# A ring of adjacency tiles fetched in pairs

## The edit

The transfers of `panel` now bring two tiles each, into two neighbouring places of the ring; a half has 53 tiles, so its odd tile (the last of the first half, the first of the second) comes alone. A transfer waits until both of its places were used. There is one semaphore for each pair of places and one more for the first tile of the second half.

```diff
--- before.py
+++ after.py
@@ -1276,7 +1276,7 @@
         sums = [s.enter_context(nc.psum_tensor(f"{tag}_sums{b}", [P, 512], fp32)) for b in range(BANKS)]
         fetched, rounded, left, rounded2, parted, used, full, emptied_a, emptied_v, *loaded = s.enter_context(semaphores(
             nc, "fetched", "rounded", "left", "rounded2", "parted", "used", "full", "emptied_a", "emptied_v",
-            *[f"loaded{b}" for b in range(RING)]))
+            *[f"loaded{b}" for b in range(RING // 2 + 1)]))
         block = s.enter_context(nc.Block())
         groups = [(src[:, g * NG:(g + 1) * NG, :], slice(g * NG, (g + 1) * NG), NG) for g in range(NT // NG)]
         groups.append((more[:], slice(NT, KTILES), MORE))
@@ -1289,12 +1289,17 @@
 
         @block.sync
         def _(sp):
-            for n in range(2 * KTILES):
+            n = 0
+            while n < 2 * KTILES:
                 h, t = divmod(n, KTILES)
+                pair = 1 if n in (KTILES - 1, KTILES) else 2
                 if n >= RING:
 
-                    sp.wait_ge(used, n - RING + 1)
-                sp.dma_start(panel[:, n % RING, :], adj[t * P:(t + 1) * P, h * HALF:(h + 1) * HALF]).then_inc(loaded[n % RING], 16)
+                    sp.wait_ge(used, n + pair - RING)
+                sp.dma_start(panel[:, n % RING:n % RING + pair, :],
+                             adj[t * P:(t + pair) * P, h * HALF:(h + 1) * HALF].rearrange("(t p) w -> p t w", p=P)).then_inc(
+                                 loaded[RING // 2 if n == KTILES else n % RING // 2], 16)
+                n += pair
 
         @block.scalar
         def _(act):
@@ -1330,7 +1335,10 @@
         def _(pe):
             def tile(h, t, buf, use, first):
                 pe.wait_ge(parted, t + 1)
-                pe.wait_ge(loaded[buf], use * 16)
+                if first and h:
+                    pe.wait_ge(loaded[RING // 2], 16)
+                else:
+                    pe.wait_ge(loaded[buf // 2], use * 16)
                 for m, of in enumerate(stationary):
                     for b in range(BANKS):
                         if first and m == 0 and h:
```

## The computation

```python
def _gcn_conv(x, src, dst, W, b, n_nodes):
    h = x @ W
    deg = jax.ops.segment_sum(jnp.ones_like(dst, dtype=h.dtype), dst, num_segments=n_nodes)
    dinv = jnp.where(deg > 0, jax.lax.rsqrt(deg), 0.0)
    norm = dinv[src] * dinv[dst]
    msg = norm[:, None] * h[src]
    out = jax.ops.segment_sum(msg, dst, num_segments=n_nodes)
    return out + b
...
x = x + _L2_gnn_ref(h, ...)     # two convolutions, 128 -> 128 -> 128
h = jnp.maximum(_layernorm(x, axis=-1), 0.0)
x = x + _L3_gnn_ref(h, ...)     # two convolutions, 128 -> 32 -> 128
```

## Baseline

| | us |
|---|---|
| median of 3 runs | 7589.86 (7588.88 to 7591.05) |
| the profiled execution's own time | 7590.54 |
| its span in the profile | 7588.7 |
| PE busy in the span | 4263.5 |
| issues of the panels of `ag2a`, first to last | 6055.2 to 6471.8 |
| issues of the panels of `ag3a`, first to last | 7070.6 to 7272.8 |

### Profiler output for the unedited kernel

How to read it: one execution, slowest core, us unless ns; L and a number is a source line. 1 busy time by engine, 2 the same in 40 slices (tenths; PEclk the granted TensorE clock), 3 DMA queues, 4 the chain that set the end, 5 groups by cost and what they waited for, 6 DMA issues and landing times. The chain is left out here.

```text
span 7588.7 us, 123473 instructions
## 1 busy us (share of the span) xinstructions
PE 4263.5 (56%) x30684; PEld 2994.1 (39%) x30684; DVE 3278.7 (43%) x7067; ACT 2478.2 (33%) x6969; POOL 3936.6 (52%) x3771
## 2 busy tenths in 40 slices
PE   6788888840000000024555555676766599899676
PEld 3678788740000000013343434444444355455333
DVE  9866666631000001256666666666666500201101
ACT  7655555520000000003444434566666500100100
POOL 0477777736777775407777775677777400000000
PEclk9887777765555555557777777788888799899888
DMA  1000000011111100114444443555555466464787
GB/s 58 1 1 1 1 1 1 1 3 34 8 7 8 7 3 30 31 36 98 103 100 103 101 101 95 132 139 141 141 138 140 124 203 197 150 198 148 303 319 301
DMA packets 738544, 703.87 MB, mean 93 GB/s; under 512 B 379653, under 2 KB 652495, under 8 KB 737007
## 3 DMA queue, kind: packets, MB, share of 16 engines
q1 hardware_dynamic: 618878, 577.55, 24.1%
q0 software_dynamic: 119616, 125.76, 9.5%
HBM read 483.60 MB, written 219.32 MB: 93 GB/s over the span
## 5 line engine op out<-in xcount | busy, mean ns | idle before, releaser
L896 POOL DMA_INDIRECT ag_got<-table,ag_slot x1760 | 1827.7, 1038 | 806.4 <-issue 541.1
L543 POOL DMA_INDIRECT edges_by_dst<-place_row,place_place x880 | 1023.0, 1162 | 294.2 <-issue 267.7
L867 ACT ACTIVATE ag_piece<-ag_sums 128x392 f16<-128x392 f32 x1760 | 782.6, 502 | 783.3 <-PE ag_sums L931 779.5
L1580 POOL DMA_INDIRECT by_src<-at_row,at_slot x880 | 848.1, 964 | 283.0 <-issue 277.4
L1015 DVE TENSOR_TENSOR acc<-acc,ag_part 128x128 f32 x1760 | 508.2, 289 | 723.0 <-PE ag_part L917 501.1
L917 PE MATMUL ag_part<-ag_sel,ag_msg 128*128 128x128 f32 x1760 | 396.9, 383 | 604.7 <-DVE ag_msg L1002 604.7
L455 PE MATMUL look<-place_base,place_loT 128*128 128x49 f32 x3520 | 631.7, 326 | 166.6 <-ACT place_loT L377 92.3
L455 PEld LDWEIGHTS look<-place_base,place_loT 128*128 128x128 f32 x3520 | 611.8, 236 | 178.4 <-issue 99.0
L917 PEld LDWEIGHTS ag_part<-ag_sel,ag_msg 128*128 128x128 f32 x1760 | 377.7, 292 | 668.0 <-issue 663.1
L931 PE MATMUL ag_sums<-ag_piece,ag_kept_i 128*128 128x392 f16 x1760 | 577.9, 393 | 70.8 <-ACT ag_piece L867 57.6
L856 ACT ACTIVATE ag_kept_i<-bd_ident_h,bd_keep 128x128 f16<-128x128 f16 x1760 | 617.4, 412 | 0.0
(11 more groups left out here) (364 smaller groups left out, 7242.6 us busy)
## 6 DMA issues: line engine op xcount, KB each, us to landing
adjacency<-ag_piece SPq DMA_DIRECT2D x1761, 98.0 KB, 2.1
ag2a_panel<-adjacency SPq DMA_DIRECT2D x106, 784.0 KB, 4.3
ag2b_panel<-adjacency SPq DMA_DIRECT2D x106, 784.0 KB, 4.3
ag3a_panel<-adjacency SPq DMA_DIRECT2D x106, 784.0 KB, 5.9
ag3b_panel<-adjacency SPq DMA_DIRECT2D x106, 784.0 KB, 5.9
ag_got<-table,ag_slot POOLq DMA_INDIRECT x1760
edges_by_dst<-place_row,place_place POOLq DMA_INDIRECT x880, 2.1
by_src<-at_row,at_slot POOLq DMA_INDIRECT x880, 2.1
```

Source lines behind the costliest of these rows:

```text
L543: nc.gpsimd.indirect_dma_start(edges, bass.IndirectOffsetOnAxis(ap=place[:, g, u:u + 1], axis=0), row[:, g, u, :], None).then_inc(scattere ...
L867: nc.scalar.activation(piece[:, n, g * K + m, :], sums[n][(g * K + m) % 2][:, 0:W], ACT.Copy).then_inc(emptied, 1)
L896: nc.gpsimd.indirect_dma_start(got[:, g, u, :], None, table, bass.IndirectOffsetOnAxis(ap=slot[:, g, u:u + 1], axis=0)).then_inc(arrived[g ...
L1580: nc.gpsimd.indirect_dma_start(k["by_src"], bass.IndirectOffsetOnAxis(ap=slot[:, g, u:u + 1], axis=0), row[:, g, u, :], None).then_inc(mov ...
```

## Expected

The wide products were taken as bound by compute, the two narrow ones by transfers. 7590 us plus 90 for the narrow turns plus 4 for late starts, less some 10, gave 7675 us, range 7635 to 7700.

## On the chip

Change in run time: +2.4%.

| | before | after |
|---|---|---|
| median, us | 7589.37 (7588.17 to 7591.05, 4 runs) | 7775.55 (7773.08 to 7777.09, 4 runs) |
| ratio to before, 95% interval | | 1.0245 (1.0227 to 1.0263) |
| profiled execution: its own time, its span, us | 7590.54, 7588.7 | 7776.32, 7774.5 |
| first issue to first matmul in `ag2a`, `ag2b`, `ag3a`, `ag3b`, us | 4.6, 4.6, 4.7, 4.6 | 7.4, 6.7, 6.8, 7.0 |
| first to last panel matmul in `ag2a`, `ag2b`, us | 427.5, 427.6 | 427.9, 426.7 |

The kernel became slower by 186 us. The two wide products kept their length; the two narrow ones grew by 89.0 and 84.7 us, 173.7 together; the four later starts add 2.8 + 2.1 + 2.1 + 2.4 = 9.4 us. That is 183 of the 186 us.

What follows compares the result with a forecast made beforehand.

Steps and rivals of the forecast that it cites:

- The direction and the place: Whole kernel: slower, chance 0.87; the loss in the two narrow products, 90 us in both, while the wide ones stay compute-bound.
- The cause: Ring of four in the narrow products: a pair's places come free together, it lands together, and DMA engines idle between pairs.
- The size: Whole kernel: from 7590 to 7675 us, with 90 us from the narrow products and 4 us from late starts.
- the turn of four tiles: Narrow products: four tiles round the ring take about 9.4 us instead of 7.7 us.
- its term for TensorE: Narrow products, each pair: 1.5 us of matmuls a tile, 2.95 us for two tiles with the gap.
- Flight and signalling: Narrow products, each pair: flight about 4.3 + 1.9 = 6.2 us, signalling about 0.3 us.
- the forecast's 1.7 us of loss a turn: Narrow products: +1.7 us in each of 26 turns, 45 us per product, 90 us in both.
- The later starts: Each product's first matmul waits about 1.9 us longer; nothing absorbs it in the wide ones: +4 us.
- The rival named in the forecast: Narrow products: two pairs in flight overlap, DMA share stays 1.00, only late starts count, 7596 us; chance of same time 0.10.
- The deduction of 10 us: Whole kernel: some 10 us less for single tiles at the turn of the halves and overlap of neighbouring pairs.

## Looking back

### Why the prediction was wrong

**The direction and the place were right.** The forecast said that the two wide products, bound by TensorE, would keep their length, and that the two narrow ones, bound by the transfers, would leave the byte rate (the pace at which the DMA engines are never idle). The wide ones took 427.9 and 426.7 us (427.5 and 427.6 before); the narrow ones lost their DMA share (the mean busy share of the core's DMA engines) of 1.00, now 0.74 and 0.75, and grew from 204.8 and 206.4 to 293.8 and 291.1 us.

**The cause was right.** Main cause of the 186 us: with pairs a ring of four places has only two units, each freed late and each usable late, so the transfer queue runs dry in every turn (four tiles, two pairs). With the same pairs in six places the kernel took 7591.93 us, ratio 1.0002 (0.9993 to 1.0012), and the DMA share was 0.99 and 0.98. The transfers of two tiles were kept there, so the transfer's size isn't to blame.

**The size was half of what came, and the step that failed is the turn of four tiles, in its term for TensorE.** The forecast put the turn at 9.4 us: one flight (from issue to landing) of 6.2 us, 2.95 us of TensorE for two tiles, 0.3 us of signalling. Measured over the 46 turns of the changed kernel in which the second pair follows the first at once, it is 11.32 us. Flight and signalling were right: 6.54 us from the issue of the pair that closes the loop to its first matmul, where the forecast had 6.5. The term that was mis-sized is TensorE's: the first pair of a turn took 4.75 us from its first matmul to its last (4.13 to 5.41), not 2.95. The forecast read 1.5 us a tile from a stretch in which TensorE never waited over half a microsecond and kept its clock, and 14 matmuls do take 2.82 us at that clock. In the changed kernel TensorE waits 3.5 to 4.3 us in nearly every turn, is then granted half its speed (0.50 for 5.9 us behind one such wait), and the slow part falls on the very pair whose places the loop waits for. The Trainium skill, TensorE: Matmul & The Clock Gate, section "HAM oscillation — how this bites in real kernels", describes a matmul loop that waits for a DMA in each step, loses the clock in the wait and starts each step slow; the trace here agrees, with a granted clock of 0.80 over the narrow product.

The size of that term is shown inside one run. With three idle matmuls added after each pair (7750.3 us) turns of both kinds occur. In 17 turns the first pair ran at the full clock (2.82 us) and the turn took 9.46 us, as forecast; in 25 the first pair took 4.42 us and the turn 11.05 us. The difference is 1.6 us in both, and the wait for the transfer is the same, 6.6 us from issue to first matmul. With 26 turns in each of two products, the forecast's 1.7 us of loss a turn is 88 us; 1.6 to 1.8 us more a turn for the slow pair is another 83 to 94; with 9.4 us of later starts the sum is 181 to 191 us, an estimate beside the measured 186.

**But the clock can't be bought back that simply.** Six added matmuls after each pair brought the clock to 0.96 over both narrow products and the time only from 7775.55 to 7763.05 us; eight once a turn gave 7777.32 us with the clock at 0.92 to 0.94; three after each pair did best, 154 us above the kernel of before on the same chip with the clock at 0.91. With six and eight the pairs mostly came one at a time, and flights grew to 8.0 and 7.4 us (medians), so that turns stayed near 11 us. The changed kernel itself has two turns with spaced pairs and the full clock, and they took 10.43 and 10.76 us. So the 9.4 us were seen where the second pair follows close behind the first, and how much of the 186 us a full clock alone would give back is not shown. Why a flight is longer when it is issued late in another one's flight is open: it wasn't tried by itself.

**The later starts were mis-sized slightly.** The forecast had 1.9 us for each product and let the narrow ones absorb it; the first matmul came 2.8, 2.1, 2.1 and 2.4 us later, counted from the first issue.

**The rival named in the forecast fell.** It kept the DMA share at 1.00 by overlap of the two pairs, 7596 us. That is what six places do, not four.

**The deduction of 10 us was half right.** It was made for the single tiles at the turn of the halves and for overlap of neighbouring pairs. The ten tiles around the turn of the halves did take less, 25.6 and 25.1 us where ten tiles at 11.32 us for four take 28.3. Overlap gave nothing: the 6.54 us above are the forecast's flight and signalling in full.

**Either half of the pairing is enough to leave the byte rate.** With single-tile transfers merely issued two at a time the kernel took 7689.1 us (DMA share 0.89 and 0.88), and with single tiles merely awaited two at a time 7733.1 us (0.85 and 0.86). Each had been expected below 7630 us, with a share of 0.95 or more.

### What to carry to other kernels

Count a ring in units that are freed and awaited together: pairing the transfers of a ring of four leaves one pair in flight while the other is multiplied. What cured it here was room for a third pair (7591.93 us); added matmuls that keep TensorE busy left at least 154 of the 186 us. In a stage where the DMA share is 1.00, a grouping that lets the queue run dry once a turn loses the byte rate, here from a share of 1.00 to 0.74. And when a change puts waits of some microseconds before matmuls on the loop, price the matmuls behind the wait at half clock, here 4.1 to 5.4 in place of 2.8 us for 14 of them.

### What the hardware showed beyond that

- The DMA engines don't start again at once: in the changed kernel the queue was empty when a pair was issued at 7167.79 us; no bytes moved until 7168.75 us, and up to 7170.5 us the rate was 129 and then 280 GB/s before 423 was reached.
- A pair flies 6.3 us when nearly alone (wide product), 8.3 us in a queue that is never dry (six places, 414 GB/s). For a DMA issued on the GpSimd path the Trainium skill, DMA: Bandwidth & Descriptors, section "Anatomy of one DMA — SWDGE (gpsimd) path", has about 2.0 us and the bytes at 436 GB/s, by which 1568 KB would take an estimated 5.7 us; the transfers here go out from SyncE and took longer.
- A low clock didn't need the longest waits: with three added matmuls after each pair, waits of 2.3 and 2.8 us stood before pairs at full speed (2.82 us) and before pairs at mostly half speed (4.50 and 4.12 us) alike. What decides between the two is open.
